# Graph attention on one core: the neighbour maximum's score differences move from VectorE and ScalarE to TensorE

## The diff under test

The row gets a third word per head, SEG = 67. `hyperbolic_prepare` splits `s_j` into three bf16 parts whose sum is `s_j` again: the upper half of its own word, then two parts in the two halves of the new word. In the loop, TensorE computes the differences of all chunks in PSUM: the product of minus the identity with `away` (now bf16), and three products of the identity with the three parts, each repeated over the 128 columns, all four into one bank per chunk. `short` is now four banks of PSUM, one for each chunk of a group, and VectorE only takes the maxima. `share` and `shorten` go. TensorE waits for `away_ready`, `landed` and for the maximum of the chunk four before (`taken`); it counts `scored`, for which VectorE waits before each maximum, and ScalarE's `refill` in place of `taken`.

```diff
@@ -50,7 +50,7 @@
 STEP = 2.0 ** 100
 RW = 8
 W_ROW = D + 4
-SEG = DH + 2
+SEG = DH + 3
 TRASHES = 32
 SHARE = 2
 ROWC = CHP + 2 * BUCKETS
@@ -1445,6 +1445,9 @@
         roots, ln = Roots(nc, m), NormTiles(m)
         block = ctx.enter_context(nc.Block())
         Y = g.big[:, 0:T * H * SEG].rearrange("p (t q w) -> p t q w", q=H, w=SEG)
+        Y_half = g.big[:, 0:T * H * SEG].bitcast(BF16).rearrange("p (t q w) -> p t q w", q=H, w=2 * SEG)
+        left = m.sb("left", [P, T, H])
+        left_half = left[:].bitcast(BF16).rearrange("p t (q w) -> p t q w", w=2)
         msg = msg_dram.ap().rearrange("n (h w) -> n h w", w=SEG)
         by_dve = lambda t: t % 3 == 2
 
@@ -1753,7 +1756,10 @@
             v.tt(S["c"], S["c"], S["fx"], ALU.mult)
             dve.sem_inc(ends, 1)
             dve.wait_ge(moved, T)
-            nc.vector.tensor_tensor(Y[:, :, :, DH], sel[:, :, H:2 * H], over_features(S["c"], H), ALU.mult)
+            v.tt(Y[:, :, :, DH], sel[:, :, H:2 * H], over_features(S["c"], H), ALU.mult)
+            v.tt(left[:], Y[:, :, :, DH], Y_half[:, :, :, 2 * DH + 1], ALU.subtract)
+            c.step(nc.vector.tensor_copy(Y_half[:, :, :, 2 * DH + 4], left_half[:, :, :, 1]))
+            c.step(nc.vector.tensor_tensor(Y_half[:, :, :, 2 * DH + 5], left[:], left_half[:, :, :, 1], ALU.subtract))
             c.step(nc.vector.tensor_tensor(Y[:, :, :, DH + 1], sel[:, :, 0:H], over_features(S["c"], H), ALU.mult))
             c.wait()
             dve.sem_inc(scored, 1)
@@ -1769,18 +1775,18 @@
 
 
 
-    PER = GRP * 2 - 1
     tail = LAST // 16 * 16
     STRIPS = -(-CH // P)
     LEFT = CH - (STRIPS - 1) * P
     with ExitStack() as ctx:
         m = Mem(nc, ctx, "nmax")
         rows = m.sb("rows", [P, BODY, H * SEG])
-        sj_of = rows[:].rearrange("p c (h w) -> p c h w", w=SEG)[:, :, :, DH]
+        halves = rows[:].bitcast(BF16).rearrange("p c (h w) -> p c h w", w=2 * SEG)
+        PARTS_AT = (2 * DH + 1, 2 * DH + 4, 2 * DH + 5)
         ring_row = m.sb("ring_row", [P, BODY], I32)
-        away = m.sb("away", [P, BODY, P])
-        short = m.sb("short", [P, 2, H, P])
-        shared = m.sb("shared", [P, 2, H, P])
+        away = m.sb("away", [P, BODY, P], BF16)
+        minus_ident = m.sb("minus_ident", [P, P], BF16)
+        short = m.ps("short", [P, GRP, H, P])
         minus_local = m.sb("minus_local", [P, CHP])
         best = m.sb("best", [P, T, H])
         tmp = m.sb("tmp", [P, T, H])
@@ -1789,8 +1795,8 @@
         p_l = m.ps("p_l", [P, STRIPS, P])
         local_of = m.sb("local_of", [P, STRIPS, P], BF16)
         local_turn, local_made, local_out = (m.sem(n) for n in ("local_turn", "local_made", "local_out"))
-        staged, taken, vec, shares, turn, reduced, placed, away_ready = (m.sem(n) for n in (
-            "staged", "taken", "vec", "shares", "turn", "reduced", "placed", "away_ready"))
+        staged, scored, taken, vec, turn, reduced, placed, away_ready = (m.sem(n) for n in (
+            "staged", "scored", "taken", "vec", "turn", "reduced", "placed", "away_ready"))
         emptied, scores_in = m.sem("emptied"), m.sem("scores_in")
         landed = [m.sem(f"landed_{r}") for r in range(RING)]
         stored = [m.sem(f"stored_{r}") for r in range(RING)]
@@ -1802,7 +1808,7 @@
         def _(sp):
             sp.wait_ge(emptied, 1)
             for h in range(H):
-                at = slice(h * SEG + DH, (h + 1) * SEG)
+                at = slice(h * SEG + DH, h * SEG + DH + 2)
                 sp.dma_start(g.scores[:, 0:T - 1, h, :], msg_dram.ap()[0:(T - 1) * P, at].rearrange(
                     "(t p) w -> p t w", p=P)).then_inc(scores_in, 16)
                 sp.dma_start(g.scores[0:tail, T - 1, h, :], msg_dram.ap()[(T - 1) * P:(T - 1) * P + tail, at]
@@ -1837,31 +1843,11 @@
                                                 bias=minus_local[:, bass.ds(at + q, 1)])
                 last.then_inc(away_ready, 1)
 
-            def share(i, r):
-                act.wait_ge(landed[r], i * (16 * GRP) + 16 * GRP)
-                act.wait_ge(away_ready, i * RING + (r + 1))
-                if not (isinstance(i, int) and i * RING + r < 2):
-                    act.wait_ge(taken, i * (RING * PER) + (r - 1) * PER)
-                q = r * GRP + GRP - 1
-                for h in range(H):
-                    last = nc.scalar.activation(shared[:, r % 2, h, :], away[:, q, :], ACT.Identity, scale=-1.0,
-                                                bias=rows[:, q, h * SEG + DH:h * SEG + DH + 1])
-                last.then_inc(shares, 1)
-
             def refill(i, r):
-                act.wait_ge(taken, i * (RING * PER) + (r + 1 - RING) * PER)
+                act.wait_ge(scored, (i * RING + r + 1 - RING) * GRP)
                 act.wait_ge(stored[r], i * 16)
                 stage(i * BODY + r * GRP, r)
                 distance(i * BODY + r * GRP, r)
-
-            def turn_of(i, first=False, last_turn=False):
-                share(i, 0)
-                if not first:
-                    refill(i, RING - 1)
-                for r in range(1, RING):
-                    share(i, r)
-                    if not last_turn:
-                        refill(i + 1, r - 1)
 
             for r in range(RING):
                 stage(r * GRP, r)
@@ -1870,12 +1856,11 @@
             nc.scalar.copy(local_of[:, 0:GRP, :], p_l[:, 0:GRP, :]).then_inc(local_made, 1)
             nc.scalar.copy(local_of[:, GRP:STRIPS - 1, :], p_l[:, GRP:STRIPS - 1, :]).then_inc(local_made, 1)
             nc.scalar.copy(local_of[0:LEFT, STRIPS - 1, :], p_l[0:LEFT, STRIPS - 1, :]).then_inc(local_made, 1)
-            turn_of(0, first=True)
-            for i in range(1, LOOPS - 1):
-                turn_of(i)
+            for i in range(1, LOOPS):
+                for r in range(RING):
+                    refill(i, r)
                 if i <= T + 1:
                     nc.scalar.activation(g.acc[:, i - 1, :], g.iota[:, 0:1].broadcast_to([P, D + H]), ACT.Copy, scale=0.0)
-            turn_of(LOOPS - 1, last_turn=True)
 
         @block.gpsimd
         def _(pool):
@@ -1892,6 +1877,22 @@
                 count = min(P, CH - k * P)
                 last = nc.tensor.transpose(p_l[0:count, k, :], g.rec[0][:, k * P:k * P + count, 2], g.ident[:])
             last.then_inc(local_turn, 1)
+            pe.wait_ge(placed, 1)
+            for i in range(LOOPS):
+                for r in range(RING):
+                    pe.wait_ge(away_ready, i * RING + (r + 1))
+                    pe.wait_ge(landed[r], i * (16 * GRP) + 16 * GRP)
+                    for q in range(GRP):
+                        j = r * GRP + q
+                        if i + r:
+                            pe.wait_ge(taken, (i * RING + r - 1) * GRP + q + 1)
+                        nc.tensor.matmul(short[:, q, :, :], minus_ident[:],
+                                         away[:, j, :].unsqueeze(1).broadcast_to([P, H, P]), start=True, stop=False)
+                        for n, part in enumerate(PARTS_AT):
+                            last = nc.tensor.matmul(short[:, q, :, :], g.ident_b[:],
+                                                    halves[:, j, :, part].unsqueeze(2).broadcast_to([P, H, P]),
+                                                    start=False, stop=n == len(PARTS_AT) - 1)
+                        last.then_inc(scored, 1)
             for t in range(T):
                 pe.wait_ge(reduced, t + 1)
                 for h in range(H):
@@ -1903,40 +1904,23 @@
             c = Count(dve, vec)
             v = Vector(nc, dve, c)
             nc.vector.memset(g.scores[:, T - 1, :, :], 0.0).then_inc(emptied, 1)
+            nc.vector.tensor_scalar(minus_ident[:], g.ident_b[:], -1.0, None, ALU.mult)
             nc.vector.tensor_scalar(minus_local[:], g.rec[0][:, :, 2], -STEP, None, ALU.mult).then_inc(placed, 1)
             v.did(nc.vector.memset(g.big[:, 0:(T + 1) * H * P], -STEP))
-            t = Count(dve, taken)
-
-            def shorten(r, q):
-                t.step(nc.vector.tensor_tensor(
-                    short[:, q % 2, :, :], sj_of[:, r * GRP + q, :].unsqueeze(2).broadcast_to([P, H, P]),
-                    away[:, r * GRP + q, :].unsqueeze(1).broadcast_to([P, H, P]), ALU.subtract))
 
             def turn_of(i):
-                t.enter(i, RING * PER)
                 tiles = tiles_of(nc, mybir.EngineType.DVE, g.pair_tile[0], i * (BODY // 2), BODY // 2)
                 for r in range(RING):
-                    dve.wait_ge(away_ready, i * RING + (r + 1))
-                    dve.wait_ge(landed[r], i * (16 * GRP) + 16 * GRP)
-                    if not (isinstance(i, int) and i + r == 0):
-                        t.wait()
-                    shorten(r, 0)
                     for q in range(GRP):
-                        if q < GRP - 2:
-                            if q:
-                                t.wait()
-                            shorten(r, q + 1)
-                        t.wait(1 if q < GRP - 2 else 0)
```

(11 more changed lines are left out.)

## The program it belongs to

```python
logx = logmap0(xh).reshape(H, n, DH)
s_i = jnp.einsum('hnd,hd->nh', logx, att[:, :DH])
s_j = jnp.einsum('hnd,hd->nh', logx, att[:, DH:])
alpha = leaky_relu(s_i[dst] + s_j[src], 0.2)
m = segment_max(alpha, dst, num_segments=n)
a = exp(alpha - m[dst])
a = a / clip(segment_sum(a, dst)[dst], MIN_NORM)
out = segment_sum(logx[:, src] * a, dst)
```

## The kernel as it stood

| | |
|---|---|
| time, median of 3 runs | 7967.58 us (7956.64 to 7968.62) |
| span of the profiled execution | 7973.3 us; the profile gives no other time for it |
| TensorE busy | 48% |
| VectorE busy | 46% |
| ScalarE busy | 20% |
| GpSimd busy | 70% |
| read and written in DRAM | 130 GB/s over the span |

### Its profile

One profiled execution on the slowest core, in us unless ns is written; L12 is line 12 of the kernel. 1 busy time (PEld: TensorE's weight loads), 2 busy tenths in 40 slices (PEclk: granted clock), 3 DMA queues, 4 the chain that ended last, 5 costly groups with the idle time before them and its releaser, 6 DMA issues. The chain is left out here.

```text
span 7973.3 us, 59200 instructions
## 1 busy us (share of the span) xinstructions
PE 3846.6 (48%) x13692; PEld 2687.3 (34%) x13692; DVE 3672.6 (46%) x7473; ACT 1612.5 (20%) x6746; POOL 5587.3 (70%) x5895
## 2 busy tenths in 40 slices
PE   4003006666667777795565650000007776755564
PEld 2001004444455666543344430000005553344343
DVE  6002004333356666553233347888877775223233
ACT  0000001111100000120000024444446673100000
POOL 6777767777777777506777735777768991477775
PEclk8556557877789999997767665555559998776766
DMA  4002002222256666633333336666666773333334
GB/s 121 3 3 68 3 27 104 105 105 105 105 180 202 206 203 202 162 126 118 102 103 102 103 51 165 202 201 201 201 180 222 242 242 134 120 102 103 102 102 93
DMA packets 422842, 1041.18 MB, mean 131 GB/s; under 512 B 160844, under 2 KB 185712, under 8 KB 415858
## 3 DMA queue, kind: packets, MB, share of 16 engines
q0 software_dynamic: 227264, 560.82, 25.1%
q1 hardware_dynamic: 195250, 476.71, 18.3%
HBM read 719.15 MB, written 318.00 MB: 130 GB/s over the span
## 5 line engine op out<-in xcount | busy, mean ns | idle before, releaser
L889 POOL DMA_INDIRECT rel_rows<-relation_rows,rel_ring_row x1664 | 1626.9, 978 | 940.7 <-issue 500.9
L901 PE MATMUL rel_sums<-rel_rows,rel_hot 128*128 128x256 f32 x3328 | 1280.3, 551 | 899.5 <-DMA rel_rows<-relation_rows,rel_ring_row 899.3
L901 PEld LDWEIGHTS rel_sums<-rel_rows,rel_hot 128*128 128x128 f32 x3328 | 871.1, 274 | 1308.8 <-DMA rel_rows<-relation_rows,rel_ring_row 1146.8
L1886 POOL DMA_INDIRECT nmax_rows<-messages,nmax_ring_row x832 | 867.9, 1043 | 395.4 <-issue 252.4
L790 POOL DMA_INDIRECT both_rows<-batch_normed,both_ring_row x832 | 830.5, 998 | 253.9 <-issue 244.2
L925 DVE TENSOR_TENSOR g_acc<-rel_sums,g_acc 128x256 f32 x832 | 353.0, 424 | 1412.3 <-PE rel_sums L901 1350.1
L718 POOL DMA_INDIRECT rows_by_src<-spread_rows,spread_ring_place x832 | 805.6, 968 | 275.5 <-issue 252.9
L578 POOL DMA_INDIRECT records_by_dst<-sort_ring_rec,sort_ring_place x784 | 776.9, 991 | 251.0 <-issue 237.6
L693 PE MATMUL spread_p_r<-g_big,spread_hot_t 128*128 x1664 | 588.5, 516 | 397.3 <-ACT spread_hot_t L632 397.3
L2046 POOL TENSOR_SCALAR att_hot<-g_iota,g_rec 128x128 f32<-128x128 f32 x832 | 588.7, 728 | 54.7 <-PEq L2089 40.8
L807 PE MATMUL both_sums<-both_rows,both_hot 128*128 128x257 f32 x1664 | 462.4, 425 | 263.2 <-DMA both_rows<-batch_normed,both_ring_row 262.9
(11 more groups left out here) (433 smaller groups left out, 5681.6 us busy)
## 6 DMA issues: line engine op xcount, KB each, us to landing
kept_rows<-nmax_rows SPq DMA_DIRECT2D x208, 528.0 KB
g_big<-kept_rows SPq DMA_DIRECT2D x208, 528.0 KB, 4.5
both_out_rows<-rows_by_src SPq DMA_DIRECT2D x208, 520.0 KB, 3.7
rel_rows<-relation_rows,rel_ring_row POOLq DMA_INDIRECT x1664, 2.8
att_local_row<-local_of_edge SPq DMA_DIRECT2D x52, 512.0 KB
relation_rows<-mix_table SPq DMA_DIRECT2D x25, 1024.0 KB, 3.9
relation_rows<-fin_table SPq DMA_DIRECT2D x25, 1024.0 KB, 3.9
rows_by_src<-spread_rows,spread_ring_place POOLq DMA_INDIRECT x832, 2.4
```

What stands on the lines that cost most here:

```text
L889: pool.indirect_dma_start(rows[:, j, 0:words], None, table, bass.IndirectOffsetOnAxis(ap=ring_row[:, j:j + 1], axis=0)).then_inc(landed[r] ...
L901: last = nc.tensor.matmul(sums[:, 2 * r + q // 2, 0:width], hot[:, j, :], rows[:, j, :], start=q % 2 == 0, stop=q % 2 == 1)
L1886: pool.indirect_dma_start(rows[:, j, :], None, msg_dram.ap(), bass.IndirectOffsetOnAxis(ap=ring_row[:, j:j + 1], axis=0)).then_inc(landed[ ...
```

## A guess before measuring

GpSimd's gathers, lengthened by VectorE operations with two SBUF inputs, were taken to bound the edited stage. 76.4 - 0.8 - 0.2 - 1.2 - 1.0 - 0.2 = 73.0 us off 7967.6 gave 7894.6 us, range 7878 to 7935.

## Timing with the edit

The changed kernel takes 7885.67 us in the median of 4 runs (7883.58 to 7890.86), the kernel before 7966.77 us in the median of 4 (7956.64 to 7968.62): 81.1 us less, a ratio of 0.99 with a 95% interval of 0.9887 to 0.9913. The forecast was 7894.6 us, with 7878 to 7935 as its range.

What follows compares the result with a forecast made beforehand.

Steps and rivals of the forecast that it cites:

- What bounds the stage: `neighbour_max` stage: GpSimd's gather plus its issue, 1.043 + 0.305 = 1.348 us, sets the beat; VectorE needs less, about 1.20 us.
- Term 1: Gathers of `neighbour_max`: without L1933's second SBUF input, L1911 and L1847, gathers return to 0.949 us, saving 76.4 us.
- The analogy of L925: L925, an addition with one PSUM input, left a gather at 0.95 us; the new maximum has the same operand places.
- Term 2: Four TensorE products per gather take 0.89 us at 2.4 GHz, under the 1.254 us beat; granted clock about 0.9, zero cost.
- The second rival: TensorE's clock swings between its two levels, beat 1.33 us per gather, kernel 7957 us; chance 0.03.
- Term 3: VectorE's maximum reading PSUM takes 0.70 us, 2.8 us of 5.0 per group, hidden.
- Term 4: Rows of 1072 bytes, not 1056: hidden in steady stretch, 0.8 us more in padding groups, 0.2 us in `attend`.
- Term 5: ScalarE's refill waits for TensorE's count; row numbers are staged at most 14.1 us in, against 20 needed: zero cost.
- Term 6: Stage end: last landing to last maximum goes from 4.8 us to an assumed 6, costing 1.2 us.
- Term 7: Score split in `hyperbolic_prepare` delays the message stores by 1.0 us; `minus_ident` ahead of `placed` adds 0.2 us.
- The maximum that still holds gathers: Rival: the beat stays 1.348 us, only L1847 and L1911 go, kernel 7967 us; chance 0.04.
- the transfers that bind: Rival: transfers or the ring bind partly at the faster beat, half the gain goes, kernel 7931 us; chance 0.07.

Runs made afterwards that it cites:

- third experiment: Kernel before the change with `short` and `shared` in PSUM, VectorE and ScalarE still computing them and TensorE idle: 7972.01 us, ratio 0.999.
- In the first: Changed kernel with the maximum reading a fixed SBUF tile of zeros in place of the PSUM scores: 8050.03 us, ratio 1.0084.
- seventh experiment: Changed kernel with the L910 and L819 comparisons each split into four 128-column operations with a scalar per partition as second operand: 7808.33 us, ratio 0.9797.
- one part: Changed kernel keeping only the upper bf16 half of the score, two products per gather, no third word or splitting: 7888.56 us, ratio 0.99.
- full computation: Changed kernel with spread padding rows, one-hot tiles from one SBUF input and 272-byte rows per head, all score parts kept: 7763.0 us, ratio 0.9744.

## Looking back

### Why the prediction was right, by its steps

**What bounds the stage: right.** The beat was gather plus 0.30 us of issue before and is so after. The first product of group 201 comes (5835.60 - 4835.17) / 200 = 5.002 us per group after the first; 5.016 was forecast, 5.398 it was.

**Term 1, the gathers: right, in cause and size.** 76.4 us were forecast; 200 x (5.398 - 5.002) = 79.2 came, since the free gather is 946 ns in this execution and not 949. The cause is shown from both sides, by the maximum with an SBUF tile and by the added work on PSUM. What the gathers longer than 965 ns took beyond 946 ns was 80.4 us in the kernel before, and no gather is that long after.

The analogy of L925, on which the term was built, was the right one, but the row chosen for it could not show it. The L925 that runs when the gather starts at 4008.31 ends at 4008.45, 0.14 us later, and by the rule of the last section an operation with two SBUF inputs in its place would have added only 0.01 us. The trace did hold the evidence: 172 gathers of the relation sums start at least 0.05 us into an L925 that runs for 0.18 us more, and the longest takes 958 ns. The Trainium skill, "SBUF — State Buffer", section "SBUF: two separate sides", says that a VectorE instruction with two SBUF inputs and a GpSimd instruction that reads SBUF lock each other out of a shared pair of ports; besides two SBUF inputs it names only VectorE's modes that use two ports. The runs agree as to which maximum holds gathers: 1128 ns with two SBUF inputs, 948 with one. Which port it is, no run here shows.

**Term 2, TensorE: right.** 0.2155 us per product where 0.222 was taken, with three that read a repeated bf16 word no dearer than the one that doesn't. The clock was granted at 0.98 over the 990 us, nearly always the level of 2.4 GHz; about 0.9 had been expected. The second rival, the swing between the two levels, is hardly there: each gather uses another of four banks, 5.002 - 4 x 0.86 = 1.56 us of each group are without products, and in windows of 100 us the clock stayed at 0.95 to 1.00. So what the Trainium skill, "TensorE: Matmul & The Clock Gate", section "A second HAM failure mode: psum-queue depth-cycling", says of such streams doesn't hold for this one. The run with seven products, 1.51 us per gather, is bound by TensorE; where between 0.86 and 1.51 that begins was not run, and the beat of 1.25 us is the estimate.

**Term 3, the maximum: right.** 692 ns for 700; VectorE waits 430.0 us for TensorE in the stage.

**Term 4, more bytes: right where hidden, wrong in sign in the padding.** The DMA share is 0.72, 0.69 was forecast. The seven padding intervals take (5887.25 - 5835.60) / 7 = 7.38 us, less than the 7.62 of before, not more. Their limit is the row that all partitions read, as the run with spread padding shows, and not the number of bytes; why they got 0.24 us shorter stays open. Still they set the end, as the prediction had it. From the last maximum to the second relation sum, a stretch that holds `attend`, it took 2.6 us less, so `attend` showed no cost.

**Term 5, the refill: right.** Behind its first gather GpSimd waited twice for row numbers, 9.8 us in all, both times in the padding; before it was 8.7 us.

**Term 6, the tail: small and of the other sign.** From 5887.25 to the last maximum's end, 5891.63, it is 4.4 us; 4.8 it was, and 6 was taken. The allowance for the low clock was not needed.

**Term 7, ahead of the stage: mis-sized.** 1.2 us were forecast, the stretch grew by 4.7. The three operations of the split are worth what was said: from L1756's start to the first store it was 1.33 us, and the same two points are now 2.34 us apart, +1.0. What was left out is the store itself. The prediction counted 1.5% more bytes in the gather, in `kept_rows` and in `attend`, but took the stores of the messages as unchanged, although the whole stage waits for them. From the first store to the first gather it was 36.1 us and is 38.6, +2.5, of which `minus_ident` is 0.2; the runs with other lengths put that down to the length of the pieces. The other 1.2 us lie ahead of the split, in unchanged code. The same point shifts by as much without the change: the kernel before with its tiles in PSUM, which has no split either, comes to its first store 1.3 us later after the gathers than the kernel before did.

Terms 1, 4, 6 and 7 miss by -2.8, -2.5, -1.6 and +3.5 us, together -3.4: 76.4 us in place of 73.0. The other 4.7 us up to the medians' 81.1 lie behind the stage (the -2.6 us above) and in the scatter of executions; no run separates them.

**The rivals.** The maximum that still holds gathers, the swinging clock and the transfers that bind are each excluded by a row of the profile after: 962 ns at most, 0.98, and 9.8 us of waiting for row numbers. TensorE as the bound is real at seven products and away at four.

### What to carry to other kernels

Where GpSimd's gathers set the beat, look for each long VectorE operation that reads two tensors from SBUF, and give it an input in PSUM; its own time may stay the same. Where that can't be done, several short operations with a scalar operand hold less. Remove all of the long ones in a stage, since the one that is left may hit later gathers for longer. Don't let padding read one row, and try a row's length with a word more before taking a word for free.

### What the runs showed of the hardware beyond that

**When a gather is held.** Not each gather that meets an operation with two SBUF inputs is lengthened. The traces give a simple rule, as an inference from their times: a gather is held if such an operation began at least 0.05 us before it and is still running 0.13 us after its start, and then it takes 0.946 us plus the time from that point of 0.13 us to the operation's end. The examples: the subtraction of the third experiment runs 0.44 us past the start of the gather of 5403.67, 0.44 - 0.13 = 0.31 us. In the first, the first maximum ends 0.60 us past the start of the gather of 5401.12, 0.47. In the kernel before, L910 ends at 4017.62, 0.54 us past the start of the gather, 0.41. These are the lengthenings seen.

It was compared with all gathers of the stage in three traces. In the kernel before 603 are longer than 965 ns, with the maximum from SBUF 391, in the kernel before with its tiles in PSUM 379; all but 2 of these 1373 meet the condition, and their times agree with the rule within 0.02 us. The two are at the edge, with an operation begun 0.03 us before the gather. No gather that clearly meets the condition was spared. An operation that begins within a gather does not hold it: with the maximum from SBUF the latest one that held began 0.045 us before its gather. Nor are operations held up much in their turn: of the 832 maxima there, 12 take more than 715 ns and the longest takes 759. That is less than a lock for the whole of both instructions, as the page of the Trainium skill cited above has it: VectorE's operation keeps a gather off to its own end, but a gather does not keep an operation off for its whole length. The operations with a scalar operand of the seventh experiment show the same in the gather above: L911 ends at 3661.33, 0.20 us past the gather's start, and the gather of 1.01 us is 0.06 longer than a free one. The rule was read from traces; no run was made for it alone.

**One row is slow to read.** 1.01 of the DMA engines' time at 128 GB/s with one row, 0.73 at 235 GB/s with 128 rows.

**A length of piece can cost more than its bytes.** The stores of the messages, two runs to a row. From the second row on, both were profiled on one chip; the first row has the two profiles of the comparison; the share is that of the 16 DMA engines in the 35 us from the first store.

| runs | bytes of a piece | first store to first gather, us | last issue to first waiter, us | DMA share |
|---|---|---|---|---|
| before; changed | 264; 268 | 36.1; 38.6 | 4.35; 6.41 | 79.5%; 100.4% |
| tiles in PSUM; seven products | 264; 268 | 39.4; 42.0 | 5.14; 6.27 | 104.4%; 126.2% |
| one part; spread padding | 264; 268 | 35.0; 36.6 | 3.11; 4.79 | 64.8%; 79.9% |
| 272 bytes; changed again | 272; 268 | 34.6; 37.4 | 2.76; 5.55 | 46.8%; 82.3% |
| full computation; 276 bytes | 272; 276 | 34.6; 37.7 | 2.71; 5.84 | 46.4%; 85.7% |

In each row the length that is no multiple of 8 is slower, by 1.6 to 3.1 us to the first gather (1.4 to 3.2 with the runs of the same chips that are not shown). Across rows the numbers overlap, so only a row's own two may be compared: 264 bytes take 5.14 us to the first waiter in one row, 268 bytes 4.79 in another. And the share makes three levels of it, not two: 264 bytes need about 0.8 of the engines' time of 268, and 272 bytes, a multiple of 16, little over half of the time of 268 or 276. That the line runs at multiples of 8, or of 16, rests on these four lengths.
